# Row scatters of a mixture of experts that wait for the tile before

### What is the reference?

```python
x = x + _L1_xattn_ref(_layernorm(x), ctx_2048, ctx_2048, ...)   # linear attention
x = x + _L1_ffn_ref(_layernorm(x), ...)                         # mixture of experts
...
scores = softmax(x2d @ wg_router.T)
topk_w, topk_idx = top_k(scores, 6)
pos = cumsum(one_hot(topk_idx.reshape(-1)), axis=0) - 1         # slot of each token in its expert
valid = pos_in_e < C
xe = zeros((E, C, D)).at[flat_idx, safe_pos].add(x_rep)         # rows scattered to slots
ye = (silu(xe @ w_gate) * (xe @ w_up)) @ w_down
y  = sum(ye[flat_idx, safe_pos] * topk_w)
sh = silu(x2d @ ws_gate) * (x2d @ ws_up) @ ws_down              # shared expert
return y + sh
```

### What does the change do?

The wait for the last tile's landing holds for every tile but the first. The eighth tile (number 7) is scattered in linear attention, after the root for the next group. `find_slots` is split in two, and for the third group its second part comes later, after the last group's variance; TensorE does the last output sum of linear attention ahead of the router's transposes.

```diff
-EARLY_ROWS = 2 * GROUP - 1
+EARLY_ROWS = 2 * GROUP
...
-    def find_slots(self, dve, g):
+    def lift_ranks(self, dve, g):
         size = SPANS[g][1] - SPANS[g][0]
         ranks = self.pairs[:, 0:size * NE].rearrange("p (t e) -> p t e", e=NE)
+        slot = self.group(self.slot, g)
+        dve.wait_ge(self.ranked.sem, self.ranked.at(g))
+        self.then(dve, dve.tensor_scalar(slot, ranks, float(CAP), float(DROPPED), ALU.is_ge, ALU.mult))
+        dve.tensor_tensor(slot, slot, ranks, ALU.add).then_inc(self.lated.sem, 1)
+
+    def find_slots(self, dve, g):
+        self.lift_ranks(dve, g)
+        self.place_rows(dve, g)
+
+    def place_rows(self, dve, g):
...
     def scatter(self, pool, t):
         if t in [a for a, b in SPANS]:
             pool.wait_ge(self.placed.sem, self.placed.at(SPAN_OF[t]))
-        if 1 <= t <= EARLY_ROWS:
+        if t >= 1:
             pool.wait_ge(self.mem.scattered[(t - 1) % SCATTERS].sem, 16 * TOPK * ((t - 1) // SCATTERS + 1))
...
-                for t in range(GROUP, EARLY_ROWS):
+                for t in range(GROUP, EARLY_ROWS - 1):
                     router.scatter(pool, t)
                 router.root(pool, G - 1)
+                router.scatter(pool, EARLY_ROWS - 1)
                 router.root(pool, G)
...
                 router.rank(pe, G - 2)
+                sum_up(B - 1)
                 router.turn(pe, 2 * (G - 1))
-                sum_up(B - 1)
                 router.logits(pe, G - 1)
...
                 normalize(B - 1)
-                router.find_slots(dve, G - 2)
+                router.lift_ranks(dve, G - 2)
                 router.shifts(dve, G - 1)
                 router.scale(dve, G - 1)
                 update(B - 1)
                 dve.wait_ge(counted.sem, counted.at(B - 1))
                 router.variance(dve, G)
+                router.place_rows(dve, G - 2)
                 router.soften(dve, G - 1)
```

More of the change, by code:

```diff
@@ L1086, in rank @@
         pe.matmul(out, self.ones16[:, :], self.group(self.before, g), start=False, stop=True).then_inc(self.ranked.sem, 1)
-    def find_slots(self, dve, g):
+    def lift_ranks(self, dve, g):
         size = SPANS[g][1] - SPANS[g][0]
         ranks = self.pairs[:, 0:size * NE].rearrange("p (t e) -> p t e", e=NE)
+        slot = self.group(self.slot, g)
[6 more added lines that the diff above has]
+    def place_rows(self, dve, g):
+        size = SPANS[g][1] - SPANS[g][0]
         slot, lanes = self.group(self.slot, g), self.lane[:, :].unsqueeze(1).to_broadcast([P, size, NE])
@@ L1093, in find_slots @@
         slot_f = self.group(self.slot_f, g)
-        dve.wait_ge(self.ranked.sem, self.ranked.at(g))
-        self.then(dve, dve.tensor_scalar(slot, ranks, float(CAP), float(DROPPED), ALU.is_ge, ALU.mult))
-        dve.tensor_tensor(slot, slot, ranks, ALU.add).then_inc(self.lated.sem, 1)
         dve.wait_ge(self.lated.sem, self.lated.at(g))
```

### What did one profiled run look like?

How to read it: one execution, slowest core, us unless ns; L and a number is a source line. 1 busy time by engine, 2 the same in 40 slices (tenths; PEclk the granted TensorE clock), 3 DMA queues, 4 the chain that set the end, 5 groups by cost and what they waited for, 6 DMA issues and landing times. The chain is left out here.

```text
span 2132.6 us, 42470 instructions
## 1 busy us (share of the span) xinstructions
PE 1855.6 (87%) x12207; PEld 1255.6 (59%) x12216; DVE 1263.8 (59%) x4137; ACT 1027.1 (48%) x2698; POOL 727.6 (34%) x707
## 2 busy tenths in 40 slices
PE   7999999998999888644899999989987798999755
PEld 4677777774655555522566666654545556777532
DVE  6666666665776244532643343466989744655698
ACT  5555555553333443200244444437879633444587
POOL 3333333330000105362155555652310005676410
PEclk9999999999999998877999999999998898999998
DMA  8970000000000001151377777630010021212100
GB/s 302 312 225 0 0 0 0 0 1 0 0 0 0 2 1 63 47 200 64 91 161 169 167 173 163 99 98 1 2 62 1 14 64 40 45 35 43 44 18 23
DMA packets 145605, 145.52 MB, mean 68 GB/s; under 512 B 49376, under 2 KB 133568, under 8 KB 145344
## 3 DMA queue, kind: packets, MB, share of 16 engines
q1 hardware_dynamic: 122432, 113.81, 18.2%
q0 software_dynamic: 23040, 30.01, 8.1%
HBM read 137.12 MB, written 66.44 MB: 95 GB/s over the span
## 5 line engine op out<-in xcount | busy, mean ns | idle before, releaser
L1709 POOL DMA_INDIRECT expert_sums<-moe_rows_in,moe_to x128 | 198.2, 1549 | 155.3 <-DMA expert_sums<-moe_rows_in,moe_to 82.2
L1782 PE MATMUL moe_gate<-moe_places,moe_xt 128*128 x512 | 176.0, 466 | 3.3 <-issue 1.9
L1975 DVE COPY moe_ht_e<-moe_turned 128x256 f32<-128x256 f32 x128 | 54.3, 424 | 200.3 <-PE moe_turned L1790 181.8
L3324 DVE CUSTOM_DVE_ANT_0 ctxt<-wa_score,early 128x128 f32<-128x128 f32 x512 | 114.2, 286 | 95.6 <-PE wa_score L3175 95.6
L570 ACT ACTIVATE ga_prob<-ga_score,ga_neg_max 128x128 f32<-128x128 f32 x256 | 99.6, 390 | 125.7 <-DVE ga_neg_max L443 125.7
L3136 POOL TENSOR_TENSOR ctxt<-ctxt,wa_top 128x512 f32<-128x512 f32 x128 | 131.6, 1040 | 71.7 <-DVE wa_top L3324 71.7
L2065 POOL TENSOR_TENSOR ln_rstd<-ln_var,half 128x4 f32<-128x4 f32 (+1 forms) x16 | 21.4, 1339 | 361.8 <-DVE ln_var L2061 361.8
L190 POOL TENSOR_TENSOR ga_q_inv<-ga_q_sum,half 128x4 f32<-128x4 f32 x64 | 64.4, 1007 | 224.3 <-DVE ga_q_sum L426 224.3
L3273 ACT ACTIVATE wa_pt<-wa_turned 128x512 f32<-128x512 f32 x128 | 76.4, 598 | 133.3 <-PE wa_turned L3184 133.3
L325 PE MATMUL ga_summed<-ga_wo,ga_out_t 128*128 128x256 f32 x512 | 121.2, 380 | 0.7 <-ACT ga_out_t L578 0.7
L1782 PEld LDWEIGHTS moe_gate<-moe_places,moe_xt 128*128 128x128 f32 x512 | 91.1, 190 | 47.5 <-issue 12.5
(11 more groups left out here) (491 smaller groups left out, 4782.6 us busy)
## 6 DMA issues: line engine op xcount, KB each, us to landing
moe_places<-in_L_ffn_packed SPq DMA_DIRECT2D x128, 608.0 KB
slot_x<-zeros SPq DMA_DIRECT2D x24, 1076.0 KB, 14.9
moe_rows_in<-slot_x SPq DMA_DIRECT2D x128, 134.5 KB
wa_v<-v_ctx SPq DMA_DIRECT2D x16, 180.0 KB, 3.1
early<-in_L_xattn_Wq SPq DMA_DIRECT2D x5, 512.0 KB, 7.6
x<-in_x SPq DMA_DIRECT2D x4, 512.0 KB, 9.7
ga_wo<-in_L_xattn_Wo SPq DMA_DIRECT2D x1, 2048.0 KB, 14.7
expert_sums<-zeros SPq DMA_DIRECT2D x2, 1024.0 KB, 8.1
```

What stands on the lines that cost most here:

```text
L1709: pool.indirect_dma_start(out=mem.sums[j % SUMS], out_offset=bass.IndirectOffsetOnAxis(ap=to[:, j:j + 1], axis=0), in_=y[:, j, :], in_offs ...
L1782: last = pe.matmul(both[j % 2][:, 0:2 * FE], xt[:, j % 2, c, :], packed[:, place, c * 2 * FE:(c + 1) * 2 * FE].rearrange("p a n -> p (a n) ...
L3324: ins = dve.tensor_tensor_reduce(unit[:, x, :], score[k % 3][:, x * P:(x + 1) * P], w.table[:, k, x, :], 1.0, NEVER, ALU.add, ALU.max, top ...
```

### What were the times without the change?

| | |
|---|---|
| time, median of 3 runs | 2137.11 us (2129.21 to 2142.04) |
| profiled execution: its time / its span | 2134.44 us / 2132.6 us |
| busy over the span: TensorE, VectorE, ScalarE, GpSimd | 87%, 59%, 48%, 34% |
| TensorE busy in 920 to 940, 940 to 960, 960 to 980 us | 13.84, 4.99, 0.00 of 20 us |
| TensorE busy in 1000 to 1020 us | 20.00 of 20 us |
| GpSimd busy in 920 to 940, 940 to 960, 960 to 980 us | 15.12, 15.42, 15.12 of 20 us |

### What was predicted before the run?

TensorE was taken to set the pace where the change acts, finishing the shared expert before the first expert's rows. An earlier experts' start and one or two mostly hidden microseconds made about 31 us off 2137: 2106 us, range 2092 to 2127.

### What happened to the run time?

Run time went down by 2.1%.

| | before | after |
|---|---|---|
| time, median of 10 runs each | 2125.52 us (2119.20 to 2142.04) | 2081.35 us (2073.64 to 2097.05) |
| profiled execution: its time / its span | 2134.44 / 2132.6 us | 2075.92 / 2074.2 us |
| TensorE busy in 20 us stretches from 920, 940, 960 us | 13.84, 4.99, 0.00 us | 18.05, 18.80, 13.73 us |

The ratio is 0.9788, with a 95% interval of 0.9752 to 0.9824: some 45 us off (37 to 53); the medians are 44.2 us apart. The three runs known ahead of the prediction had a median of 2137.11 us; with seven more it is 2125.52 us.

The account below looks back on a forecast made before the run.

Parts of the forecast that it names:

- TensorE's idle time: Shared expert, 934 to 987 us: 18.43 and 29.54 us idle before weight loads; some 48 us were to shrink to some 10.
- The cause that the forecast named: Expert stage: something engines need by DMA, most likely their own instructions, queues behind 54 unbroken scatters, 911.44 to 980.55 us.
- The step of the sum that failed: Start of the experts: first rows turned near 1010 us instead of 1041, and all behind it moves along.
- the scatters and the shared expert both done near 1003 us: Expert stage: TensorE ready for the experts near 1003 us, about where scatters end; last landing at 995 to 1005 us.
- the 10 us assumed: Shared expert on TensorE: what would remain of 48 us of idle time once scatters pause.
- their slack: Expert stage: last landing some 20 us later was taken as slack, since first rows are fetched at 1029.02 us.
- The reordered end of linear attention: End of linear attention: reordered last output sum and slot search save one or two us, mostly hidden behind the eighth tile.
- The way to the other side: Expert stage: landings take 10 us instead of 3, eight tiles 140 us, time 2157 us; slower by over 0.5% given 0.05.

### Why was the prediction right in direction and wrong in size?

The forecast was 2106 us, 31 us off 2137 us; measured were 2081.35 us against 2125.52 us, some 45 us off by the ratio (37 to 53), below the range's lower end of 2092 us. Of the miss of 25 us, 11.6 us are the base: the three runs known then had a median of 2137.11 us. The rest is the size of the gain.

The main cause of the measured outcome is that GpSimd's row scatters no longer run on without a break while the shared expert is computed, so that TensorE's results are no longer held back from ScalarE and VectorE. With the waits alone put into the kernel before, it took 2102.48 us against 2131.18 us (ratio 0.985, some 32 us); with everything but the waits of the tenth and later tiles, 2120.48 us (0.993, some 15 us); and with a 2.9 us pause of GpSimd after every six scatters in place of those waits, 2085.53 us (0.978), the whole gain. So some 30 of the 45 us are the break's, and the rest comes from the eighth tile scattered early and the reordered end of linear attention.

- The forecast saw that TensorE's idle time coincides with the unbroken scatters, and that it would shrink once they pause. This was right, and the direction rests on it. In the kernel before, ScalarE and VectorE took TensorE's results 16 to 34 us after their recorded ends; in the kernel after, 0.04 us.
- The cause that the forecast named, that the engines' instructions or something else that they need by DMA queue behind the scatters, is not what the runs show. No packet of an instruction queue is recorded between 925 and 990 us in the kernel before, and yet ScalarE and VectorE went on at 946.31, 968.72 and 986.21 us, each time with the instruction that waited for TensorE. For the last two the trace has TensorE's signal too, 0.02 us before, though the matmuls behind them had ended, by the record, 34 and 30 us earlier. TensorE's idle times of 18.4 and 29.5 us, from which the forecast reasoned, came second-hand, through the engines that got its results late. And with waits that bound the scatters on their way to two tiles but cause no pause, little changed (2122.58 us, ratio 0.996; a result was 29.4 us late).
- The step of the sum that failed is the new start of the experts, the first rows moved "from 1041 to about 1010 us", a saving of 31 us. Counted from the start of the expert stage, so that two executions can be compared, 130 us were to become 99 us, and became 89.9 us: 40.4 us less. Two terms of it were too large. The forecast had the scatters and the shared expert both done near 1003 us, 92 us after the stage's start; the rows were fetched at 86.9 us, since only one landing was slowed by the weight loads (6.62 us, the others 2.31 to 2.81 us). And from there to the first rows moved the forecast allowed 7 us, without a row for them; they took 3.0 us.
- TensorE was to be ready at 92 us too. Its last product of the shared expert ended at 80.0 us, so it no longer set the start. It had 7.1 us of idle time behind its first product instead of the 10 us assumed, at a granted clock of 1.00 (2.4 GHz) from 920 to 980 us. In the kernel before the clock was 0.93, 0.59 and 0.50 in these three stretches; in the last, at 0.50 (1.2 GHz), TensorE did nothing.
- That the longer scatters would use up their slack and then set the start was right, and so the eighth tile scattered early had its worth: with the waits alone, and nine tiles left to the expert stage, the rows were fetched at 97.3 us instead of 86.9 us.
- The reordered end of linear attention was given one or two microseconds, most of them hidden; it brought 2.3 to 2.7 us in each of the four profiled executions that have it (15.2 to 15.3 us from the root for tiles 12 and 13, near the end of linear attention, to the start of the expert stage, against 17.6 and 17.9 us without it).
- The way to the other side, landings of 10 us, did not come: the mean of the seven waits was 3.1 us.

### What carries over to other kernels?

Where GpSimd issues dozens of indirect DMAs back to back beside computing engines, look for engines that take a result long after its recorded end, and break the run: here a gap of 2.3 to 2.9 us after every six scatters (6.6 us once) was worth some 30 us of 2126, and with the rest of the change 45 us, though it made the run of scatters longer (84.2 us for eight tiles, where nine had taken 69.1 us). When an engine sits idle, follow its wait to the engine that was late and that one's wait in turn before pricing it: the idle time of 29.5 us on TensorE ended with a result of its own that had reached VectorE 29.9 us late. And compare two profiles from a common mark near the change: identical code ahead of it differed by up to 11 us between executions.

### What did the runs show of the hardware?

An unbroken run of scatters (one every 1.28 us, 48 and more) made TensorE's results reach ScalarE and VectorE up to 34 us late, in three kernels: the first ones by 1.4 to 10 us, the later ones by 16 to 34 us. Where the trace has TensorE's signal, the waiting engine started 0.02 us after it, so what came late was the signal: in the kernel before at 968.70 us for a matmul that had ended, by the record, at 935.03 us. Other signals in the same stretch were held back less. VectorE took ScalarE's result, done at 946.90 us, at 946.94 us; but TensorE started 0.9 to 1.1 us after VectorE's lists were ready (951.54 to 952.63 us in the kernel before), where it took about 0.06 us in the three kernels with breaks. Six scatters in a row did no such harm; in the three kernels without breaks the first late results showed after twelve to fourteen, in the kernel before from 927 us on, with the first scatter of the stage at 911.44 us. What in the chip holds the signals back, whether TensorE's last writes or the signals' own way, and whether GpSimd's issuing or the DMA transfers do it, stays open: each of the kernels with breaks paused both together.
